# A fused embedding, recurrence and expert block on one core: the image part in two halves, and the calls in another order

**Profiler page.** The page is one execution under the profiler, slowest core; times in us unless marked ns, Lnnn a source line. Parts: engine busy times, 40 slices in busy tenths (PEclk is TensorE's granted clock), DMA queues, the critical chain, the costliest instruction groups (busy, mean ns, idle before and its releaser), DMA issues. The chain is left out here.

```text
span 220.9 us, 3788 instructions
## 1 busy us (share of the span) xinstructions
PE 189.3 (86%) x1259; PEld 144.2 (65%) x1259; DVE 148.4 (67%) x529; ACT 87.2 (39%) x221; POOL 74.1 (34%) x123
## 2 busy tenths in 40 slices
PE   0388663998999999999999999586999879999994
PEld 0374552686867887866967797474957646867662
DVE  2986367737849463957839965968584779786560
ACT  2012421345434445444342242313645444738540
POOL 2802699053725523933635215503000022000000
PEclk9999999999999999999999999965699999999999
DMA  7900000000000000000000000000000000000010
GB/s 213 343 31 1 0 0 0 3 0 3 0 3 1 0 3 0 0 3 0 0 3 1 0 3 0 3 1 0 0 1 11 10 0 12 10 0 18 3 36 18
DMA packets 2354, 4.06 MB, mean 18 GB/s; under 512 B 400, under 2 KB 1552, under 8 KB 2336
## 3 DMA queue, kind: packets, MB, share of 16 engines
q1 hardware_dynamic: 1728, 3.05, 4.1%
q10 hardware_dynamic: 608, 0.77, 1.2%
HBM read 3.24 MB, written 0.59 MB: 17 GB/s over the span
## 5 line engine op out<-in xcount | busy, mean ns | idle before, releaser
L1625 PE MATMUL PS<-XHL,W1h 128*128 128x384 f32 x48 | 19.1, 398 | 0.0
L776 POOL TENSOR_SCALAR ve<-mv 128x6 f32<-128x6 f32 x6 | 1.7, 280 | 51.4 <-DVE mv L1209 51.4
L1637 PE MATMUL PS<-CT,PK 128*128 128x384 f32 x48 | 16.9, 352 | 0.1
L1626 PE MATMUL PS<-XHL,W1l 128*128 128x384 f32 x48 | 17.0, 354 | 0.0
L1160 DVE TENSOR_TENSOR YI<-PS,KC 128x256 f32<-128x256 f32 x24 | 10.1, 420 | 9.6 <-PE PS L1475 9.2
L1475 PE MATMUL PS<-PI,AT 128*128 128x128 f32 x96 | 15.9, 290 | 0.1
L931 ACT ACTIVATE xT<-PS,CL 128x384 f32<-128x384 f32 x24 | 13.1, 580 | 7.0 <-PE PS L1626 6.9
L1491 PE MATMUL PS<-QT,YI 128*128 128x128 f32 x96 | 14.8, 277 | 0.2 <-DVE YI L1160 0.2
L1487 PE MATMUL PS<-YI,QT 128*128 128x128 f32 x72 | 12.2, 292 | 2.9 <-DVE YI L1160 2.9
L876 ACT COPY PI<-PS 128x256 f32<-128x256 f32 x18 | 6.7, 372 | 20.1 <-PE PS L1487 19.8
L931 ACT ACTIVATE FAB<-PS,CL 128x384 f32<-128x384 f32 x24 | 13.1, 579 | 3.4 <-PE PS L1626 3.3
(11 more groups left out here) (216 smaller groups left out, 496.1 us busy)
## 6 DMA issues: line engine op xcount, KB each, us to landing
KC<-in_consts SPq DMA_DIRECT2D x1, 706.0 KB, 6.4
out_h<-H SPq DMA_DIRECT2D x6, 96.0 KB, 1.6
ARCH<-in_w SPq DMA_DIRECT2D x1, 512.0 KB, 9.1
AW<-in_attw SPq DMA_DIRECT2D x1, 484.0 KB, 8.0
PT<-in_patches SPq DMA_DIRECT2D x1, 384.0 KB, 3.7
RW<-in_rows ACTq DMA_DIRECT2D x1, 296.0 KB, 6.9
W<-in_w SPq DMA_DIRECT2D x1, 256.0 KB, 9.2
HT<-in_text ACTq DMA_DIRECT2D x1, 192.0 KB, 4.0
```

Source lines behind the costliest of these rows:

```text
L1625: mm(z, W1h[:, e * EH:(e + 1) * EH], xhl, start=True, stop=False)
L1626: mm(z, W1l[:, e * EH:(e + 1) * EH], xhl, start=False, stop=True).then_inc(z_ready, 1)
L1637: mm(PS[:, C_BANK[x % 2], 0:HALF * P], PK[:, e * P:(e + 1) * P], gates_of(u), start=True, stop=True).then_inc(c_ready, 1)
```

**Old kernel.**

- runs: 219.96 us median of 3 (219.35 to 220.77)
- profiled execution, its own time: 222.68 us
- its span, first to last instruction: 220.9 us
- PE busy, DVE busy: 189.3 us (86%), 148.4 us (67%)
- ACT busy, POOL busy: 87.2 us (39%), 74.1 us (34%)
- mean granted TensorE clock: 0.967 of full

**Task.**

```python
# 1. tokens of the image: 64 patches of 192 numbers
tokens = layernorm(patches, ln1_g, ln1_b) @ W1 + b1
tokens = layernorm(tokens, ln2_g, ln2_b)
tokens = concatenate([tokens, tokens, tokens], axis=1)
h = silu(layernorm(tokens @ Wp1 + bp1, lnp_g, lnp_b)) @ Wp2 + bp2
h = concatenate([h, txt], axis=1)                      # 192 + 77 tokens of 64
# 2. a recurrence over the tokens, on layernorm(h), added to h
S = S * dec[:, None, :] + sa[:, :, None] * b[:, None, :] + v[:, :, None] * k[:, None, :]
o = einsum('bvk,bk->bv', S, r)
h = h + (groupnorm(o) + bonus) * g @ W_o
# 3. eight experts, the best two per token, on layernorm(h), added to h
y = relu(x @ W1[e] + b1[e]) @ W2[e] + b2[e]            # all eight are computed
h = h + sum over e of y * combine[:, e]
```

**Patch.**

**The image part in halves.** Its four tiles become two halves of two tiles (`HALVES`). Each half has its own counters (`half_...`), its own PSUM bank (6 or 7, for products and transposes alike), and its own transfer of the patches. Every call of the image part takes the half as an argument: `patch(a)`, `even(a)`, `lift(a)`, `image(i, a)`. `image(5, a)` writes what its half gives: half 0 what unit 0 needs (and part of 1), half 1 the rest; `proj` of unit 0 waits for half 0 alone, that of units 1 to 3 for both.

**Evictions first.** `lift`, which evicts the transposes of the patches, stands ahead of the small preparations (`small`, `mixes`), where it stood behind the small ones.

**Waits.** The first W2 product (`back(0, 0)`) no longer waits for `mv3_ready`. `split(i)` waits for `xd_ready` of the group before. **The list of calls** is reordered throughout: on ACT the rounding of the weights (`factors`) comes ahead of `proj(0, 0)`; on POOL the rest of the rounding (`residue`) ahead of `image(2, ...)`; steps 1 to 5 of the scan ahead of most of the last round's levels; `split(1)`, `rest(1)`, `feat(1, ...)` and `rank(1)` ahead of the first `front`. No operation on the data is added; the image part's instructions are cut into smaller ones.

```diff
+        HALVES = (range(0, 2), range(2, 4))
...
+            patch(0)
+            patch(1)
+            words()
+            even(0)
+            even(1)
             texts()
+            lift(0)
+            lift(1)
+            small()
             mixes()
             clear()
-            image(0)
+            factors()
+            image(0, 0)
+            image(0, 1)
             proj(0, 0)
-            factors()
-            image(1)
-            image(2)
+            remain()
+            residue()
+            image(1, 0)
+            image(1, 1)
+            image(2, 0)
             lora(0, 0)
-            image(3)
+            image(2, 1)
+            image(3, 0)
+            image(3, 1)
+            image(4, 0)
+            blank()
             cum(0, 0)
-            blank()
...
+            tlt(1, 3, 1)
+            step(1)
+            out(1, 1)
             products(2, 0)
             keep(2, 0)
-            tlt(1, 2, 1)
-            step(1)
-            lt(1, 3, 1)
+            read(1)
+            fuse(1, 1)
             turn(2, 0)
             lora(2, 1)
+            apply(2, 0)
+            step(2)
+            cum(2, 1)
+            read(2)
             lt(2, 0, 0)
-            tlt(1, 3, 1)
-            cum(2, 1)
-            read(1)
-            out(1, 1)
-            apply(2, 0)
+            step(3)
+            stats(0)
+            tlt(2, 0, 0)
+            read(3)
+            centre(0)
+            lt(2, 1, 0)
+            step(4)
+            tlt(2, 1, 0)
             hats(2, 1)
-            fuse(1, 1)
             gates(2, 1)
-            tlt(2, 0, 0)
-            lt(2, 1, 0)
-            step(2)
+            lt(2, 2, 0)
+            read(4)
             products(2, 1)
-            read(2)
-            stats(0)
-            tlt(2, 1, 0)
+            step(5)
+            tlt(2, 2, 0)
+            keep(2, 1)
+            read(5)
             turn(2, 1)
-            lt(2, 2, 0)
-            step(3)
-            keep(2, 1)
-            centre(0)
-            tlt(2, 2, 0)
-            read(3)
             apply(2, 1)
             heads(0)
+            stats(1)
+            centre(1)
             lt(2, 3, 0)
             lt(2, 0, 1)
             att(0)
             tlt(2, 3, 0)
             tlt(2, 0, 1)
+            lt(2, 1, 1)
+            tlt(2, 1, 1)
+            heads(1)
+            split(0)
+            lt(2, 2, 1)
+            att(1)
+            tlt(2, 2, 1)
+            lt(2, 3, 1)
             out(2, 0)
-            step(4)
-            lt(2, 1, 1)
-            read(4)
-            tlt(2, 1, 1)
-            step(5)
-            split(0)
+            rest(0)
+            feat(0, 0)
+            tlt(2, 3, 1)
+            feat(0, 1)
+            split(1)
+            rest(1)
+            out(2, 1)
+            rank(0)
             fuse(2, 0)
-            remain()
-            read(5)
-            lt(2, 2, 1)
-            stats(1)
-            tlt(2, 2, 1)
-            rest(0)
-            lt(2, 3, 1)
-            feat(0, 0)
-            feat(0, 1)
-            tlt(2, 3, 1)
-            centre(1)
-            heads(1)
-            rank(0)
-            att(1)
             choose(0)
-            out(2, 1)
+            feat(1, 0)
+            feat(1, 1)
             fuse(2, 1)
             parts(0)
+            rank(1)
             weights(0, 0)
-            split(1)
-            rest(1)
             front(0, 0)
-            feat(1, 0)
-            front(0, 1)
-            feat(1, 1)
-            front(0, 2)
-            rank(1)
             weights(0, 1)
-            front(0, 3)
             choose(1)
             parts(1)
+            front(0, 1)
+            weights(1, 0)
+            front(0, 2)
+            weights(1, 1)
+            front(0, 3)
+            step(6)
             back(0, 0)
             back(0, 1)
+            back(0, 2)
+            read(6)
             front(1, 0)
-            back(0, 2)
-            weights(1, 0)
+            step(7)
             front(1, 1)
-            weights(1, 1)
-            back(0, 3)
-            step(6)
-            fold(0)
-            read(6)
+            read(7)
             front(1, 2)
...
-            sp.dma_start(PT[:, :, :], patches).then_inc(l_patch, 16)
+            for a, q in enumerate(HALVES):
+                sp.dma_start(PT[:, q.start:q.stop, :], patches[:, q.start:q.stop, :]).then_inc(half_patch[a], 16)
...
-            def factors():
+            def residue():
...
+            def image(i, a):
                 if i % 2 == 0:
-                    rsqrt0(2 + i // 2, IMAGE)
...
+                dve.wait_ge(half_var[a], count)
+                dve.wait_ge(half_rs[a], count)
+                for q in HALVES[a]:
                     last = TS(dst(q), src(q), mv0[:, q, 0:1], rs0[:, q, 0:1], ALU.subtract, ALU.mult)
...
+            def patch(a):
+                dve.wait_ge(half_patch[a], 16)
+                variances(lambda q: PT[:, q, :], HALVES[a], half_var[a])
...
+            def even(a):
+                normalised(lambda q: xh0[:, q, :], lambda q: PT[:, q, :], a, 1).then_inc(half_xh[a], 1)
...
+            def lift(a):
+                dve.wait_ge(l_cols, 16)
+                dve.wait_ge(half_tr[a], 1)
+                for h in range(2):
+                    last = TS(xT0[0:PH, h, a * 2 * P:(a + 1) * 2 * P], PS[0:PH, 6 + a, h * 2 * P:(h + 1) * 2 * P],
+                              col("ln1_g")[0:PH, h:h + 1], col("ln1_b")[0:PH, h:h + 1], ALU.mult, ALU.add)
+                last.then_inc(half_nt[a], 1)
+
...
+                t = slice(tiles.start, tiles.stop)
+                product = PS[:, 6 + a, 0:G * D].rearrange("p (g d) -> p g d", g=G)
+                features = PS[:, 6 + a, 2 * P:3 * P]
+
+                def biased(dst, name):
+                    dve.wait_ge(half_mm[a], i // 2 + 1)
+                    c0.link(TT(dst[:, t, :], product, RW[:, ROWS[name]].unsqueeze(1).to_broadcast([P, G, D]), ALU.add))
+                    variances(lambda q: dst[:, q, :], tiles, half_var[a])
+
...
+                    side_by_side(tiles, n0[:, t, :], half_var[a], half_rs[a], 4).then_inc(half_xh[a], 1)
+                    dve.wait_ge(half_tr[a], 4)
+                    src = PS[:, 6 + a, 0:2 * P].rearrange("p (q j c) -> p q j c", j=J, c=C)
+                    for u in ((0, 2), (1,))[a]:
+                        last = V.tensor_copy(XT[0:D, u, :, :, :], src[0:D, :, :, :])
+                    last.then_inc(half_xd[a], 1)
...
                 dve.wait_ge(mv3_ready, i + 1)
+                if i:
+                    dve.wait_ge(xd_ready, i)
...
+            def even(a):
                 pe.wait_ge(l_ident, 16)
-                pe.wait_ge(xh_ready, 1)
+                pe.wait_ge(half_xh[a], 1)
                 for h in range(2):
-                    for q in range(4):
-                        last = transpose(PS[0:PH, 6 + h, q * P:(q + 1) * P], xh0[:, q, h * PH:(h + 1) * PH])
-                last.then_inc(tr_ready, 1)
...
+                if SLOTS[r][s] > 2:
+                    pe.wait_ge(xt_dve, 1)
+                    pe.wait_ge(xt_act, 1)
+                if SLOTS[r][s] < 4:
+                    for a in range(1 if SLOTS[r][s] == 0 else 2):
+                        pe.wait_ge(half_xd[a], 1)
+                        pe.wait_ge(half_xa[a], 1)
...
                         pe.wait_ge(l_w2, 16)
-                        pe.wait_ge(mv3_ready, 2)
```

More of the change, by code:

```diff
@@ L363, in build, with run @@
         FFN_BANK = (7, 6, 7)
-        def run(patch=skip, texts=skip, mixes=skip, clear=skip, factors=skip, blank=skip, remain=skip, image=skip, proj=skip, lora=skip, cum=skip, hats=skip,
+        def run(patch=skip, words=skip, even=skip, lift=skip, texts=skip, small=skip, mixes=skip, residue=skip,
+                clear=skip, factors=skip, blank=skip, remain=skip, image=skip, proj=skip, lora=skip, cum=skip, hats=skip,
                 gates=skip, products=skip, keep=skip, turn=skip, apply=skip, lt=skip, tlt=skip, out=skip, fuse=skip,
@@ L595, in run @@
             front(4, 0)
+            weights(2, 1)
             front(4, 1)
+            front(4, 2)
             back(3, 3)
-            front(4, 2)
-            weights(2, 1)
             front(4, 3)
@@ L1316, in fold @@
                     .then_inc(fin_done, 1)
-            run(patch=patch, texts=texts, mixes=mixes, image=image, proj=proj, lora=lora, cum=cum, hats=hats,
-                gates=gates, products=products, keep=keep, lt=lt, fuse=fuse, step=step, read=read,
+            run(patch=patch, words=words, even=even, lift=lift, texts=texts, small=small, mixes=mixes, image=image, proj=proj,
+                lora=lora, cum=cum, hats=hats, gates=gates, products=products, keep=keep, lt=lt, fuse=fuse, step=step, read=read,
                 stats=stats, centre=centre, heads=heads, att=att, split=split, rest=rest, rank=rank, choose=choose,
```

248 lines of the change are left out of this document (112 added, 136 removed).

**Predicted.** Four stages, four limits: an image chain of DVE, POOL and PE, a PE-bound dense stretch, a tail of mutual PE/DVE waits, PE-bound experts. Terms -1.0 - 1.0 + 4.1 - 5.2 - 1.1 - 2.0 + 1.6 = -4.6: 215.4 us, range 211.8 to 218.8.

**Effect.** Faster: a run takes 2.9% less time than it did.

The changed kernel takes 216.41 us (median of 6 runs, 212.93 to 217.60) beside 220.47 for the kernel before on the same chip. The ratio is 0.9706 with a 95% interval of 0.9637 to 0.9774. This ratio counts only the two of the six runs (212.93 and 215.78) that lie within 1.5% of the quickest; the medians of all runs differ by 4.1 us. The forecast was 215.4, with a span of 216.3.

The account below looks back on a forecast made before the run.

Parts of the forecast that it names:

- Start, -1.0: Start of the image part: lift ahead of small instructions removes PE's 1.03 us wait for xT, -1.0 us.
- the second transfer: Second patch transfer in the image part: covered by DVE's statistics of the first half, so no effect.
- End, -1.0: End of the image part: unit 0 needs only half 0, -1.0 us; bounds for both ends -3.2 and 0.
- if one of them landed in the image chain: Moved factors, residue and blank on ACT and POOL: put at nothing, but could cost the image part's 2.0 us gain.
- Dense stretch, +4.1: Up to heads(0): two scan steps, two reads and half 1's transposes come in, with added waits of 1.3, +4.1 us.
- Tail, -5.2: heads(0) to first front: 25.3 to 20.1 us, DVE the limit with 18.4 us work and 1.7 waiting.
- First fronts, -1.1: First four fronts: 8.64 to 7.5 us at 2.4 GHz, including +2.9 from rank(1) ahead of the first gate.
- the clock, +1.6: Near the first fronts: PE's clock falls again, later than before, costing 1.6 us; bounds 0 and +5.5.
- Rest of the experts, -2.0: Behind the first fronts: 0.5 us for weights(1, ...), and gaps of 0.84 and 1.38 fall to 0.7, -2.0 us.
- the gain stays in the image part: Rival: halves bring 2.0 us, the tail's waits only move; 218.0 us, chance 0.20.
- the clock holds: Rival: in the tail PE's clock does not fall, so the +1.6 goes; 213.8 us, chance 0.25.
- The scan starves PE: Rival: between step(2) and heads(0) scan calls waiting on DVE halve the overlap; slower, 223.2 us, chance 0.09.

Follow-up runs that it names:

- e9: Kernel before with GpSimd's two large memsets (clear) moved ahead of its first statistics: 220.45 us, ratio 0.9928.
- e1: Changed kernel with GpSimd's subtraction W1l (residue) moved right behind clear, ahead of the first statistics: 213.76 us, ratio 0.9715.
- e4: Changed kernel with 22 unread transposes filling TensorE's three gaps ahead of the experts: 215.62 us, ratio 0.9745.
- e8: From e1, small again ahead of lift, and proj(0, 1) waiting for both halves: 220.15 us, ratio 0.9925.
- e2: Changed kernel's image part, with the call list of the kernel before behind proj(0, 1) and apply(0, 0): 219.64 us, ratio 0.9938.
- e3: Image part of the kernel before, with the changed kernel's call list and waits behind apply(0, 0): 216.50 us, ratio 0.9816.
- e10: Kernel before with only scan steps 2 to 5 and their reads moved up ahead of heads(0): 225.45 us, ratio 1.0229.
- e6: Changed kernel with split(1), rest(1), feat(1, ...) and rank(1) back behind the first fronts, weights(1, ...) ahead of step(6): 223.65 us, ratio 1.0052.
- e12: From e1, 54 unread transposes in the image part, the 22 of e4, and gates(0, 0) behind image(5, 0): 215.76 us, ratio 0.9770.

**Why the prediction came out right.**

The time was right, and in part by luck: the median fell by 4.1 us for 4.6 forecast, but the terms, which were worked out on the profiles, add up to -4.6 where the pair of profiles shows -6.9. Two pieces of the 6.9 belong to the executions and not to the change: some 1.9 from the sixteen matmuls of `image(0)`, and some 1.2 in the first fronts (below). What is left, an estimate from these rows, is 3.8, near the medians. The terms were right in sign, but for the clock's, and unequal in size.

- *Start, -1.0.* The wait for `xT` went, as said. The reason was only half told: what it saved was a collision of VectorE with GpSimd's memsets (e9). `image(0, 0)` came 2.34 earlier, since the patches' transposes stand at 7.56 for 9.00: the first half's statistics began at 3.88 for 4.41, and TensorE starts with two normalised tiles in place of four. The text had put the second transfer at nothing. At `proj(0, 0)` the pair of profiles shows 2.92, of which 1.65 is the speed of the sixteen matmuls and not the change.
- *End, -1.0.* `proj(0, 1)` was forecast at 38.7 and came at 39.05. That it came so near is luck: like with like the image part gained 0.8 at most, not 2.0. The halves gained more than forecast, and `residue` took 2.0 to 2.9 back (e1; with slow matmuls in both, e1 stands 3.6 before the kernel before, beyond the bound of 3.2). The text had named that risk ("if one of them landed in the image chain, it could cost the 2.0 us") and put it at nothing; here the step failed. I had looked for room in GpSimd's queue, not at what VectorE does beside it.
- *Dense stretch, +4.1.* Measured +3.59 (90.12 against 86.53). `heads(0)` stood at 129.17 for 129.3. TensorE's waits from `step(2)` on are 1.22, for the 2.1 that I had walked out. Over the whole stretch it stood still 2.46 us for 2.52 before, so in the sum the 1.3 of added waits did not come; its busy time grew by 3.65, more than the 2.8 of the moved work. The other 0.9 of it stays open.
- *Tail, -5.2.* -3.83 (21.47 against 25.30). VectorE was busy 18.67 of these 21.47 us, for 18.4 forecast, and waited 2.80, for 1.7: the wait was the term put too small. `weights(0, 0)` came at 150.39 for 149.
- *First fronts, -1.1, and the clock, +1.6.* -1.32 in all. The clock fell again, later and for less than 7 us, as said, but its price was 0 (e4): VectorE set that stretch. In e8, where it stayed low longer, the stretch was 1.56 longer. The old list's fronts, where TensorE is busy nearly throughout, took 8.64 us in the kernel before at a clock of 0.66, and 7.42 in e2 at 0.79. So nearly all of the 1.32 is what the slow clock cost the old list in that execution, and the new list by itself changes this stretch by some 0.1. The step that failed is the addition: a price of TensorE's clock was put on a stretch that I had myself called held up by `rank(1)`.
- *Rest of the experts, -2.0.* -3.71 (53.59 against 57.30). The gaps fell by 1.94 (2.79 to 0.85), for 1.5 forecast, and two `weights(1, ...)` of 0.5 each went, of which I had counted one. The remaining 0.8 of busy time I can't assign.

Thus +3.59 and -3.83 cancel, and the gain is the experts' 5.0 us (68.35 to 63.36), where the prediction had 1.5; 3.1 had been looked for ahead of them, and 1.9 came, no more than the speed of the sixteen matmuls gives. e2 and e3 show it without the 1.2 of the clock: 67.06 with the old list, 63.10 with the new one, so 4.0. Of the rivals, "the gain stays in the image part" is refuted by e3; "the clock holds" did not happen either: it fell with no gap over 1.95 us ahead of it, though at no cost. "The scan starves PE" did not happen, but e10 shows its price: 4.4 us slower where the same steps stand in another list, with TensorE idle 4.97 us on the way to `heads(0)` for 2.52. How much of these 4.0 to 5.0 us belongs to the gate of group 1 alone stays open, since e6 added waits and a fall of the clock of its own.

**What to carry to other kernels.**

Before moving work onto GpSimd's free time, look at what VectorE runs in that window: a `tensor_scalar` from SBUF to SBUF lasted here until GpSimd's operation ended, while one that reads PSUM ran on. Price a slow clock only where the trace shows that TensorE is what the stretch waits for: it cost nothing in the new list's first fronts, and some 1.2 us in the old list's. Cut every profile at the same few instructions before comparing; it separates stages, and shows when two executions differ in a stage that nobody touched.

**What was not expected of the hardware.**

- A small VectorE instruction can last until GpSimd's operation ends, and the profile counts that as busy time: 1.36 us for 64x6 elements beside a memset, 0.15 without; 2.84 against 0.53 to 0.63 beside a subtraction of 128x1024.
- TensorE's speed in the first 20 us differs between executions of one kernel: sixteen matmuls in 3.65 or 1.97 us. The granted clock of the kernel before reads 1.00 there all the same, so the duration of a known group (the eight matmuls of `products`: 2.08 us for unit (0, 0), where the changed kernel's clock reads 0.50, and 1.13 for later units) is the better sign.
- With its gaps filled TensorE kept 2.4 GHz through the tail (e4, e12); with them it fell to 1.2 GHz, after a longest gap of 1.95 us in the changed kernel and of 1.37 in the one before.
